# Where a mixture of experts keeps its gelu: an SBUF tile, or the PSUM bank that it was computed from

### What does this kernel compute?

```python
    x = x + _L0_xattn_ref(_layernorm(x), ctx, ctx, ...)      # cross attention, 16 heads
    x = x + _L0_ffn_ref(_layernorm(x), ...)                  # self attention, then 8 experts, top 2
    x = x + _L1_xattn_ref(_layernorm(x), ctx, ctx, ...)      # cross attention
    x = x + _L1_ffn_ref(_layernorm(x), ...)                  # the last mixture: 4 layers of 4 experts, top 2

    def _moe_layer(x, rw, rb, g, b, w1, b1, w2, b2):         # one of the 4 layers; x is 32 x 128 x 128
        logits = jnp.einsum('bsh,he->bse', x, rw) + rb
        probs = jax.nn.softmax(logits, axis=-1)
        vals, idx = jax.lax.top_k(probs, K)
        ...
        xe = xhat[None] * g[:, None, None, :] + b[:, None, None, :]
        h = jax.nn.gelu(jnp.einsum('ebsh,ehf->ebsf', xe, w1) + b1[:, None, None, :], approximate=False)   # F = 512
        y = jnp.einsum('ebsf,efh->ebsh', h, w2) + b2[:, None, None, :]
        expert_out = x[None] + y
        ...
        return jnp.einsum('bse,ebsh->bsh', comb, expert_out)
```

### What was edited?

ACT computes the rounded gelu first, into `hp` as before, and then the full gelu back into the PSUM bank that it reads. The tile `h32` is gone, and with it ACT's wait for `hlo_ready`. DVE's subtraction reads the full gelu from PSUM. The first product of the next step, which overwrites the bank, waits for `hlo_ready` where it waited for `h_ready`.

```diff
-        h32 = sb("h32", [P, FT, CT])
         hp = sb("hp", [P, 2, 2, FT, CT], F32R)
...
                 act.wait_ge(r_full, FT * g + f + 1)
-                after(act, hlo_ready, FT * (g - 1) + f + 1)
-                nc.scalar.activation(h32[:, f, :], psR[:, f, :], GELU, bias=bias)
                 after(act, expert_done, g - 1)
-                nc.scalar.activation(hp[:, g % 2, HI, f, :], psR[:, f, :], GELU, bias=bias).then_inc(h_ready, 1)
+                nc.scalar.activation(hp[:, g % 2, HI, f, :], psR[:, f, :], GELU, bias=bias)
+                nc.scalar.activation(psR[:, f, :], psR[:, f, :], GELU, bias=bias).then_inc(h_ready, 1)
...
             def hidden_low(g, f):
                 dve.wait_ge(h_ready, FT * g + f + 1)
-                nc.vector.tensor_tensor(hp[:, g % 2, LO, f, :], h32[:, f, :], hp[:, g % 2, HI, f, :],
+                nc.vector.tensor_tensor(hp[:, g % 2, LO, f, :], psR[:, f, :], hp[:, g % 2, HI, f, :],
                                         ALU.subtract).then_inc(hlo_ready, 1)
...
                     if g < G:
-                        after(pe, h_ready, FT * (g - 1) + f + 1)
+                        after(pe, hlo_ready, FT * (g - 1) + f + 1)
                         three_passes(psR[:, f, :], lambda part: ws[:, l % 2, e, W1, part, P * f:P * f + P],
                                      lambda part: xe[:, k % 2, part, :], True, True).then_inc(r_full, 1)
```

### What does the profiler show before the change?

How to read it: one execution, slowest core, us unless ns; L and a number is a source line. 1 busy time by engine, 2 the same in 40 slices (tenths; PEclk the granted TensorE clock), 3 DMA queues, 4 the chain that set the end, 5 groups by cost and what they waited for, 6 DMA issues and landing times. The chain is left out here.

```text
span 2090.2 us, 42245 instructions
## 1 busy us (share of the span) xinstructions
PE 1846.8 (88%) x14688; PEld 1329.5 (64%) x14688; DVE 1411.1 (68%) x3708; ACT 1332.6 (64%) x2553; POOL 1017.5 (49%) x1162
## 2 busy tenths in 40 slices
PE   6999999699999359943988969999999999999998
PEld 3555555366665248831555647778777877787776
DVE  3777777355664337744778748777777877787775
ACT  2666666245554148832566737788878887888886
POOL 3666444234564700017777516654565456544443
PEclk9999999689998569975889969999999999999999
DMA  4444110000000147721101012111111112111111
GB/s 119 139 143 143 68 68 18 22 2 2 7 17 17 38 153 245 245 88 27 30 25 27 2 43 61 61 41 42 61 62 41 42 61 61 42 42 43 56 54 53
DMA packets 82594, 131.23 MB, mean 63 GB/s; under 512 B 13393, under 2 KB 39377, under 8 KB 79441
## 3 DMA queue, kind: packets, MB, share of 16 engines
q1 hardware_dynamic: 78288, 120.13, 18.1%
q0 software_dynamic: 4096, 8.40, 1.4%
HBM read 88.91 MB, written 39.62 MB: 61 GB/s over the span
## 5 line engine op out<-in xcount | busy, mean ns | idle before, releaser
L1514 DVE TENSOR_TENSOR m_hp<-m_h,m_hp 128x512 fp32r<-128x512 f32 x512 | 411.6, 815 | 168.7 <-ACT m_hp L1410 165.4
L1408 ACT ACTIVATE m_h<-m_psR,m_b1f 128x512 f32<-128x512 f32 x512 | 355.0, 693 | 164.4 <-PE m_psR L1653 125.8
L1410 ACT ACTIVATE m_hp<-m_psR,m_b1f 128x512 fp32r<-128x512 f32 x512 | 351.7, 687 | 0.0
L663 DVE TENSOR_REDUCE xa_M<-xa_psA 128x4 f32<-128x480 f32 x384 | 234.0, 650 | 107.5 <-PE xa_psA L894 105.3
L547 ACT ACTIVATE xa_E<-xa_psB 120x512 f32<-120x512 f32 x384 | 208.3, 594 | 139.5 <-PE xa_psB L933 139.5
L1319 POOL TENSOR_TENSOR m_yT<-m_yT,m_yg 128x512 f32<-128x512 f32 x96 | 145.3, 1513 | 264.4 <-DVE m_yg L1527 264.4
L894 PE MATMUL xa_psA<-xa_Kbd,xa_QK 32*128 32x480 f32 x768 | 235.3, 661 | 14.9 <-POOL xa_Kbd L455 10.3
L924 PE MATMUL xa_psB<-xa_Qbd,xa_QK 32*120 32x512 f32 x768 | 230.5, 663 | 0.1
L1651 PE MATMUL m_psR<-m_xe,m_ws 128*128 128x512 f32 x512 | 213.1, 416 | 0.0
L1653 PE MATMUL m_psR<-m_xe,m_ws 128*128 128x512 f32 x512 | 204.7, 400 | 0.0
L1652 PE MATMUL m_psR<-m_xe,m_ws 128*128 128x512 f32 x512 | 203.2, 397 | 0.0
(11 more groups left out here) (269 smaller groups left out, 4341.5 us busy)
## 6 DMA issues: line engine op xcount, KB each, us to landing
m_gs<-m_gd SPq DMA_DIRECT2D x128, 256.0 KB, 3.6
m_ws<-parts SPq DMA_DIRECT2D x23, 1028.0 KB, 5.8
rows<-xa_blank SPq DMA_DIRECT2D x71, 256.0 KB
parts<-xa_parts SPq DMA_DIRECT2D x16, 512.0 KB, 2.9
m_raw<-in_m_w SPq DMA_DIRECT2D x32, 256.0 KB, 4.1
m_xin<-rows SPq DMA_DIRECT2D x23, 256.0 KB, 2.8
rows<-m_yr SPq DMA_DIRECT2D x23, 256.0 KB, 2.3
xa_raw<-in_m_w SPq DMA_DIRECT2D x16, 256.0 KB, 3.7
```

The source lines that it names most:

```text
L663: nc.vector.tensor_reduce(M[:, rnd // 2, 4 * r:4 * r + 4], psA[:, a, 0:4 * S].rearrange("t (j s) -> t j s", j=4), AX.X, ALU.max, negate=Tr ...
L1408: nc.scalar.activation(h32[:, f, :], psR[:, f, :], GELU, bias=bias)
L1410: nc.scalar.activation(hp[:, g % 2, HI, f, :], psR[:, f, :], GELU, bias=bias).then_inc(h_ready, 1)
L1514: nc.vector.tensor_tensor(hp[:, g % 2, LO, f, :], h32[:, f, :], hp[:, g % 2, HI, f, :], ALU.subtract).then_inc(hlo_ready, 1)
```

### What were the times without the change?

| | us |
|---|---|
| time before, median of 3 runs | 2091.4 |
| lowest and highest of them | 2084.05, 2091.41 |
| the profiled execution's own time | 2092.02 |
| its span in the profile | 2090.2 |

### What was predicted before the run?

The prediction took TensorE to bound the mixture; 0 gained on the path and no stall from TensorE's earlier wait summed to 0, giving 2090 us, 8 times in 10 between 2083 and 2099.

### Faster or slower?

| | before | after |
|---|---|---|
| median of 3 runs, us | 2091.4 | 2058.77 |
| lowest and highest, us | 2084.05, 2091.41 | 2058.55, 2060.47 |
| span of the profiled execution, us | 2090.2 | 2056.8 |
| first and last start of a first-pass matmul into `psR` in the mixture, us | 1244.0, 2076.6 | 1236.3, 2043.2 |
| the distance between the two, us | 832.6 | 806.9 |

A forecast was written before the change was run, and what follows sets the result against it.

The forecast's parts named there:

- TensorE hardly waits now: In the mixture TensorE was busy 99.07 of 100 us, so unchanged matmuls could lose or win time only by waiting.
- DVE's 69 us are off the path, so the gain is 0: DVE's 512 subtractions would save 69 us, none on the path, as DVE already idles 168.7 us before them awaiting ACT.
- The size of the effect on DVE: Each DVE subtraction would fall by 135 ns, from 815 ns with SBUF inputs to 680 ns with one operand in PSUM.
- ACT's wait on DVE: Removing this wait before the first gelu gains nothing: of ACT's 164.4 us idle there, 125.8 us is spent on TensorE.
- TensorE's stricter wait: A part's first product waits for DVE's low part before overwriting the bank; some 1.3 us left at the tightest, no stall.
- The feared cost of ACT in PSUM: Reading and writing one bank might double that gelu from 0.6 to 1.2 us, adding about 200 us, near 2290 us.

### Why was the prediction wrong?

The prediction said: no change, 2090 us. The kernel took 2058.77 us against 2091.4. The main cause: with both of its inputs in SBUF, DVE's subtraction and POOL's instructions blocked each other, POOL's gates came late in every chunk of four experts, and TensorE, which bounds the mixture, stood still for them. With the subtraction's first operand in PSUM the blocking is gone, and the mixture takes 806.9 us instead of 832.6. These are the steps of the prediction.

**"TensorE hardly waits now": wrong.** This was read from one stretch of 100 us in which TensorE was busy for 99.07 us. Two others of the kernel before look different:

```profile
1500.00:1600.00 100.00, 96.66 (x477) 78.89 (x476) 77.88 (x179) 78.05 (x132) 62.31 (x64) 1.00 0.17 54
...
1700.00:1800.00 100.00, 96.65 (x480) 78.98 (x480) 78.44 (x170) 78.45 (x132) 65.29 (x65) 1.00 0.20 58
```

These stretches have the chunks in which POOL also prepares the next layer's weights. The waits of the kernel before, from 1300 to 2060 us, name the place (us in total, times, longest):

```profile
PEld m_psH L1638 <- POOL m_comb L1312: 30.4, 30, 2.3
...
PE m_psH L1638 <- POOL m_comb L1312: 17.3, 30, 1.8
```

Once in every chunk of four experts TensorE turns the gates of the next chunk (`m_comb`, made by POOL) in the middle of its matmuls. Each time they were late, and TensorE, the engine that bounds this stage, stood still. The after kernel has neither row. What is left there of waits for the weight loads is 2.7 us once and 1.8 us in small pieces.

Even in the stretch with 99.07 us the busy time hides part of each standstill. The end of one, in the kernel before:

```profile
1616.55 0.40 PE L1653 MATMUL m_psY<-m_hp,m_ws 128*128 128x512 f32 x1
1617.18 0.60 PE L1638 MATMUL m_psH<-ident,m_comb 128*4 128x128 f32 x4 [0.23 <-POOL m_comb L1312]
```

The matmul ahead of the first of these started at 1616.31: matmuls of this size start 0.23 us apart, but each is drawn 0.40 us long. The transposes could have started near 1616.78 and started at 1617.18. That is 0.40 us lost, of which the profile calls only 0.23 idle; a chunk of this kind lost 0.39 us.

**"DVE's 69 us are off the path, so the gain is 0": wrong, and this is the main cause of the measured gain.** DVE's own time was indeed slack. But the subtraction with both inputs in SBUF and POOL's instructions hold each other up, and POOL's gates were the last thing that TensorE waited for. All 512 subtractions before (L1514) and after (L1512), and POOL's first gate operation before (L1308) and after (L1307), with min/median/max in ns:

```profile
L1514 DVE TENSOR_TENSOR m_hp<-m_h,m_hp x512: 656/691/1771, 1248.3 to 2078.8; 128x512 fp32r<-128x512 f32 x171
L1512 DVE TENSOR_TENSOR m_hp<-m_psR,m_hp x512: 656/691/695, 1240.6 to 2045.3; 128x512 fp32r<-128x512 f32 x171
...
L1308 POOL TENSOR_SCALAR m_wa<-m_th x32: 499/632/641, 1248.6 to 2052.7; 128x4 f32<-128x4 f32 x32
L1307 POOL TENSOR_SCALAR m_wa<-m_th x32: 188/193/203, 1240.8 to 2019.1; 128x4 f32<-128x4 f32 x32
```

The timelines of DVE and of POOL in the kernel before, around one set of gates (start us, duration us):

```profile
1613.42 1.65 DVE L1514 TENSOR_TENSOR m_hp<-m_h,m_hp 128x512 fp32r<-128x512 f32 x1 [0.27 <-ACT m_hp L1410]
...
1615.15 0.69 DVE L1514 TENSOR_TENSOR m_hp<-m_h,m_hp 128x512 fp32r<-128x512 f32 x1
```
```profile
1613.23 1.29 POOL L1319 TENSOR_TENSOR m_yT<-m_yT,m_yg 128x512 f32<-128x512 f32 x1 [9.22 <-DVE m_yg L1527]
1614.49 0.63 POOL L1308 TENSOR_SCALAR m_wa<-m_th 128x4 f32<-128x4 f32 x1
1615.20 0.69 POOL L1309 TENSOR_SCALAR m_wb<-m_th 128x4 f32<-128x4 f32 x1
1615.98 0.22 POOL L1310 TENSOR_TENSOR m_wk<-m_k,m_wa 128x16 f32<-128x16 f32 x1
1616.27 0.22 POOL L1311 TENSOR_TENSOR m_wk<-m_k,m_wb 128x16 f32<-128x16 f32 x1
1616.57 0.55 POOL L1312 TENSOR_TENSOR m_comb<-m_wk 128x16 f32<-128x16 f32 x1
```

POOL's addition begins at 1613.23 and ends at 1614.52. DVE's subtraction begins at 1613.42 and ends at 1615.07, after 1.65 us: that is what is left of POOL's addition (1.10 us) and then 0.55 us of its own. POOL's next operation works on 128x4 values and takes 0.63 us. It ends at 1615.12, when the subtraction has ended. The one behind it starts at 1615.20, just after the next subtraction (1615.15), and ends with it, at 1615.89 and 1615.84. They take turns, a whole instruction at a time. The same five gate operations after the change, and the transposes of TensorE that need them:

```profile
1617.85 0.20 POOL L1307 TENSOR_SCALAR m_wa<-m_th 128x4 f32<-128x4 f32 x1
1618.13 0.20 POOL L1308 TENSOR_SCALAR m_wb<-m_th 128x4 f32<-128x4 f32 x1
1618.41 0.22 POOL L1309 TENSOR_TENSOR m_wk<-m_k,m_wa 128x16 f32<-128x16 f32 x1
1618.70 0.22 POOL L1310 TENSOR_TENSOR m_wk<-m_k,m_wb 128x16 f32<-128x16 f32 x1
1618.99 0.22 POOL L1311 TENSOR_TENSOR m_comb<-m_wk 128x16 f32<-128x16 f32 x1
...
1620.18 0.60 PE L1636 MATMUL m_psH<-ident,m_comb 128*4 128x128 f32 x4
```

From the start of the first to the end of the last they take 1.36 us instead of 2.63. The gates are there about 1 us before TensorE reaches them (1619.21 against 1620.18), and DVE's subtraction, which runs beside the last of them from 1618.53, takes 0.69 us. The distance from one set of gates to the next fell from 25.24 to 24.85 us in the plain chunks of the first three layers, from mostly 26.6 to 26.8 down to 25.75 in those with weights to prepare, and from 25.67 to 24.85 in the last layer.

These distances follow from how late the gates are. Counted from the start of the first product of the chunk's fourth expert, they are ready after 4.66 us in every kind of chunk of the kernel after, and TensorE takes them 0.98 us later. Before, they were ready after 5.98 us in the plain chunks, mostly after 6.45 to 6.60 in those with weights to prepare, and after 6.40 in the last layer. That gives an estimate of 0.34, of 0.8 to 1.0 and of 0.76 us of standstill a chunk; the distances fell by 0.39, by 0.9 to 1.0 and by 0.82. In the plain chunks only the five gate operations are slower. In the others they also begin 1 us later. In one such chunk, around 1533 us, POOL's addition ahead of them took 1.67 us instead of 1.29, and what it adds came 0.7 us later from DVE, whose own queue was behind.

The Trainium skill states this mechanism, in SBUF — State Buffer, section "Who interferes with whom": DVE has one pair of SBUF ports of its own and one that it shares with GpSimd, a DVE instruction with two SBUF inputs contends with a GpSimd instruction that reads SBUF, and who issues first has it for the whole instruction while the other blocks. This case's traces agree: with one input in PSUM the 512 subtractions never took more than 695 ns, with both in SBUF up to 1771 ns, and the timelines above show each side held until the other's instruction ends.

That this is the cause is shown by two kernels, whose low parts have wrong values while the work is the same in kind and size. With DVE's operand alone moved to PSUM, and ACT as before, the mixture took 806.8 us, the same as with the whole change (806.9; before, 832.6). With all of the change but DVE's operand, which read a tile in SBUF instead, it took 840.1 us, and the whole kernel 2093.22. That the path ran through the gates is shown by a third: the kernel before, with TensorE's transposes of the gates placed some 2.8 us later in its queue, took 2067.15 us though DVE and POOL still blocked each other, and its mixture was 20.1 us shorter, of the 25.7 us that the change gave. Of the last 5.6 us some 3 lie in the chunks with weights to prepare and 1.6 in the first chunk; which wait costs them was not settled.

**The size of the effect on DVE was right, but by luck.** 135 ns less for each subtraction were expected from the one row of the same form with an operand in PSUM, and 815 - 686 = 129 were measured. The reason was not seen: the row with 815 ns was a mean over 197 subtractions of more than 700 ns and 315 below. The median is 691 ns with the operand in either place, so PSUM made no subtraction faster that was not blocked; the row of 680 ns only happened to be one that nothing blocked. A long mean over a median of 691 ns was itself the sign of the contention.

**ACT's wait on DVE was worth nothing, as predicted.** With the new order and waits, but the copy in SBUF, the kernel took 2086.16 us against 2088.15 for the kernel before, measured beside it, a ratio of 1.0 (0.9981 to 1.002).

**TensorE's stricter wait was free, as predicted.** TensorE now waits for DVE's low part before it overwrites a bank, and some 1.3 us were expected to be left at the tightest place; 1.3 us were left. In the kernel with the new order and waits but the copy in SBUF, the mixture took 831.9 us against 832.6.

**The feared cost of ACT in PSUM did not come.** The gelu written back into the bank that it is read from took 660 ns in the mean, and the first gelu of the pair, which still goes to SBUF, 694. Where the next gelu waits for nothing, it starts 0.57 us behind the one that writes PSUM (1606.28 and 1606.85), as it did behind the one that wrote SBUF; a doubling to about 1.2 us had been feared.

### What carries over to other kernels?

Time on an engine with slack is not free if the engine holds something that a third one needs: here DVE, with 168.7 us of idle time before its subtractions, made POOL's gates ready 1.3 to 1.9 us later in a chunk, 0.98 us of which was slack, and TensorE paid the rest. Where DVE and POOL run side by side, look at the shortest operations of each for durations far over their shortest (here 632 ns against 193), and give DVE one operand from PSUM where the value is already there. And read the waits of the bounding engine for a whole stage, not its busy share in one stretch of it: here its matmuls waited 17.3 us and its weight loads 30.4 us in all, in 30 short waits for one thing, and the mixture became 25.7 us shorter.

### What did the runs show of the hardware?

- ACT can read and write one PSUM bank in one instruction without a loss. The gelu of 128x512 values into PSUM had a median of 653 ns, the same gelu into SBUF 680, and the next gelu, where it waits for nothing, starts 0.57 us behind it in either case (1606.28 and 1606.85 us after the change, 1602.87 and 1603.44 before). The Trainium skill says in ScalarE: Activation LUTs, section "Step-by-step: what each stage is for", that ACT reaches PSUM faster than SBUF; these medians agree, but no run gained by it, since ACT had slack.
- A POOL operation on 128x4 values had a median of 193 ns, and of 632 ns where a DVE subtraction with both inputs in SBUF ran beside it. Such a subtraction had a median of 691 ns and took up to 1771 ns beside POOL's work.
- TensorE's granted clock was 1.00, its upper level (2.4 GHz), in the full stretches of the mixture from 1300 to 2000 us both before and after, so the gain there is no change of clock. In the first chunk it was 0.82 before and 0.91 after. In the kernel that kept all of the change but DVE's operand, the clock fell to its lower level (1.2 GHz) behind three of five standstills of TensorE of 1.6 us, and the chunks that begin there took 1.4 us more each.
